# GCN layers: the slot's own row enters the sums as a second accumulated identity product on TensorE

**Profiler page.** One profiled execution on the slowest core, in us unless ns is written; L12 is line 12 of the kernel. 1 busy time (PEld: TensorE's weight loads), 2 busy tenths in 40 slices (PEclk: granted clock), 3 DMA queues, 4 the chain that ended last, 5 costly groups with the idle time before them and its releaser, 6 DMA issues.

```text
span 3301.7 us, 43000 instructions
## 1 busy us (share of the span) xinstructions
PE 1623.5 (49%) x10241; PEld 1391.1 (42%) x10241; DVE 1950.0 (59%) x3695; ACT 1170.5 (35%) x2657; POOL 2416.3 (73%) x2458
## 2 busy tenths in 40 slices
PE   3666664454545366666637566655666663000000
PEld 2665554444445255555535455544555552000000
DVE  6877785788877544444434544435777776634330
ACT  2666664444444233333313233323445442100000
POOL 6777777777777377777667777747777773777777
PEclk9999997656666577777767777767888886555555
DMA  5777774444444356666546666655777774212210
GB/s 144 223 219 210 215 219 114 140 143 140 148 137 124 107 188 202 196 202 202 171 138 214 192 200 198 204 172 177 252 236 253 247 254 146 96 65 76 66 64 19
DMA packets 291949, 554.04 MB, mean 168 GB/s; under 512 B 65759, under 2 KB 74205, under 8 KB 291838
## 3 DMA queue, kind: packets, MB, share of 16 engines
q1 hardware_dynamic: 216254, 478.05, 41.8%
q0 software_dynamic: 75584, 74.78, 11.4%
HBM read 309.38 MB, written 245.87 MB: 168 GB/s over the span
## 4 chain that ended last, share of the span: by engine, by line
POOL 42%; issue 15%; DMA 7%; DVE 3%; PE 1%; POOLq 1%; ACT 0%; SPq 0%; DVEq 0%; ACTq 0%
POOL GX L619 30%; POOL out_rows L663 11%; DMA GX<-tab_dram,ix 6%; DVE B L1556 0%; POOL G L619 0%; POOLq L663 0%; POOL ix L581 0%; DVE SS L1558 0%; DMA pre_dram<-PR 0%; DMA tab_dram<-yrow,seam_i 0%; PE ps L880 0%; PE ps L875 0%; DMA prow<-pre_dram,seam_i 0%; PE ps L929 0%; DVE SS L1442 0%
## 5 line engine op out<-in xcount | busy, mean ns | idle before, releaser
L619 POOL DMA_INDIRECT GX<-tab_dram,ix x1176 | 1186.1, 1009 | 354.1 <-issue 340.0
L619 POOL DMA_INDIRECT G<-in_x,ix x392 | 433.8, 1107 | 117.9 <-issue 116.8
L663 POOL DMA_INDIRECT out_rows<-G,ix x392 | 385.5, 983 | 167.3 <-issue 117.0
L619 POOL DMA_INDIRECT GX<-in_x,ix x392 | 380.1, 970 | 118.1 <-issue 115.3
L1554 DVE COPY B<-SS 128x64 f32<-128x64 f32 x84 | 20.6, 245 | 509.7 <-DMA GX<-tab_dram,ix 509.7
L741 PE MATMUL ps<-ident,G 128*128 128x128 f32 x1564 | 265.7, 297 | 46.6 <-DMA G<-tab_dram 26.7
L1104 ACT ACTIVATE rows_sb<-DH 128x512 f32<-128x512 f32 x196 | 122.1, 623 | 420.9 <-DVE DH L1525 420.9
L913 PE MATMUL ps<-W1b,TS 128*128 128x128 f32 (+1 forms) x782 | 134.5, 328 | 192.6 <-DVE DH L1525 192.6
L913 PE MATMUL ps<-W0b,TS 128*128 128x128 f32 (+1 forms) x782 | 132.3, 324 | 187.8 <-DVE DH L1525 187.8
L741 PEld LDWEIGHTS ps<-ident,G 128*128 128x128 f32 x1564 | 201.9, 155 | 53.5 <-issue 49.2
L741 PE MATMUL ps<-ident,PR 128*128 128x128 f32 x392 | 89.2, 397 | 268.8 <-ACT PR L1018 268.5
(11 more groups left out here) (292 smaller groups left out, 4617.8 us busy)
## 6 DMA issues: line engine op xcount, KB each, us to landing
tab_dram<-rows_sb SPq DMA_DIRECT2D x291, 256.0 KB
G<-tab_dram SPq DMA_DIRECT2D x291, 256.0 KB
tab_dram<-Y SPq DMA_DIRECT2D x84, 448.0 KB, 2.6
IN<-tab_dram SPq DMA_DIRECT2D x84, 448.0 KB
pre_dram<-PR SPq DMA_DIRECT2D x84, 448.0 KB
IN<-srcT_dram SPq DMA_DIRECT2D x98, 256.0 KB, 4.3
G<-in_x SPq DMA_DIRECT2D x97, 256.0 KB
rows_sb<-tab_dram SPq DMA_DIRECT2D x97, 256.0 KB, 4.9
```

The costliest lines, as they stand in the source:

```text
L619: nc.gpsimd.indirect_dma_start(out=buf[:, b, t, :], out_offset=None, in_=table, in_offset=bass.IndirectOffsetOnAxis(ap=ix[:, b, t:t + 1], ...
L663: nc.gpsimd.indirect_dma_start(out=out, out_offset=bass.IndirectOffsetOnAxis(ap=ix2[:, b, t:t + 1], axis=0), in_=OB[:, b, t, :], in_offset ...
```

**Old kernel.**

- median of three runs (lowest, highest): 3299.8 us (3297.88, 3303.4)
- the profiled execution: its own time, its span: 3303.79 us, 3301.7 us
- mean granted TensorE clock: 0.732
- PE busy: 1623.5 us, 49%
- DVE (VectorE) busy: 1950.0 us, 59%
- ACT (ScalarE) busy: 1170.5 us, 35%
- POOL (GpSimd) busy: 2416.3 us, 73%
- chain that ended last: POOL 42%, issue 15%, DMA 7%, DVE 3%, PE 1%
- the chain's costliest lines: POOL GX L619 30%, POOL out_rows L663 11%, DMA GX<-tab_dram,ix 6%

**Reference program.**

```python
def gat_layer(x, edge_attr, src, dst, W_node, W_edge, a_query, a_key, a_edge, bias):   # L0
    hn = (x @ W_node).reshape(n, H, D)
    he = (edge_attr @ W_edge).reshape(-1, H, DE)
    logits = leaky_relu(w_k[src] + w_q[dst] + w_e, 0.01)      # w_*: hn, he dotted with a_*
    ex = exp(logits - segment_max(logits, dst)[dst])
    attn = ex / segment_sum(ex, dst)[dst]
    return segment_sum(hn[src] * attn[:, :, None], dst).reshape(n, H * D) + bias + x

def gcn_conv(x, W, b, row, col, ew, n):                       # self loops of weight 1 are in row, col, ew
    xw = x @ W
    deg = segment_sum(ew, col)
    dis = where(deg > 0, rsqrt(deg), 0.0)
    norm = dis[row] * ew * dis[col]
    return segment_sum(xw[row] * norm[:, None], col) + b

x = layernorm(x + gat_layer(x, edge_attr_64, src, dst, ...))
h = gcn_conv(x, W0, b0, ...)
for W, b in ((W1, b1), (W2, b2)):
    h = gcn_conv(relu(h), W, b, ...)
x = layernorm(x + relu(h))                                    # 100000 nodes, 50000 edges, 64 features, float32
```

**Change tried.** ScalarE copies the scan's result to row order (`PR`), where VectorE added `XD` to it in the same step. TensorE takes `PR` and `XD` through two products with the identity, which accumulate in the same PSUM region, where it had one transpose of `PR`. The stored sums no longer hold the own row, so the seam adds `yrow` on VectorE. The waits move with the work: the scan waits for ScalarE's copy of the chunk two before, the load of `XD` waits for TensorE in all three layers.

```diff
--- before.py
+++ after.py
@@ -452,9 +452,7 @@
 
                 def load(k, b, free=None):
                     if free is not None:
-                        need(S["l_pre"], CH * l + free)
-                        if l < 2:
-                            need(S["l_tr"], (k + (CH * l - 1)) * 2)
+                        need(S["l_tr"], (k + (CH * l - 1)) * 2)
                     sp.dma_start(XD[:, b], tab_slots(l, k)).then_inc(l_in[b], 16)
                     if l < 2:
                         sp.dma_start(sdT[:, b, :], sdT_dram[bass.ds(k * C, C), :]).then_inc(l_in[b], 16)
@@ -867,8 +865,9 @@
 
                 def sums_T(b, q0, q1):
                     for q in range(q0, q1):
-                        last = tr(TR1[:, (q - q0) * P:(q - q0 + 1) * P], PR[:, b, 2 * q:2 * q + 2, :].rearrange("p t f -> p (t f)"),
-                                  ident[:, :])
+                        part, pair = TR1[:, (q - q0) * P:(q - q0 + 1) * P], slice(2 * q, 2 * q + 2)
+                        mm(part, lhsT=PR[:, b, pair, :].rearrange("p t f -> p (t f)"), rhs=ident[:, :], start=True, stop=False)
+                        last = mm(part, lhsT=XD[:, b, pair, :].rearrange("p t f -> p (t f)"), rhs=ident[:, :], start=False, stop=True)
                     last.then_inc(S["l_tr"], 1)
 
                 def bias_rows(b, c0, c1):
@@ -884,11 +883,11 @@
                 def gcn(k, b, half):
                     at = CH * l + k
                     pe.wait_ge(S["l_pre"], at + 1)
+                    pe.wait_ge(l_in[b], l * 2 * HALF + (half + 1) * (32 if l < 2 else 16))
                     since(S["l_ev"], at * 2)
                     sums_T(b, 0, 4)
                     since(S["l_y"], at)
                     if l < 2:
-                        pe.wait_ge(l_in[b], l * 2 * HALF + (half + 1) * 32)
                         bias_rows(b, 0, 512)
                         bias_rows(b, 512, W)
                     pe.wait_ge(S["l_ev"], at * 2 + 1)
@@ -1134,8 +1133,12 @@
                     fn(AS[:, :, 1:C1], same[:, bass.ds(k * C, C)].unsqueeze(1).to_broadcast([P, D, C]), ACT.Copy)
                     fn(ew_p, ew[:, bass.ds(k * C, C)], ACT.Copy).then_inc(S["flags_in"], 1)
 
-                def gcn(k, b):
+                def gcn(k, b, half):
                     at = CH * l + k
+                    act.wait_ge(S["l_scan"], at + 1)
+                    since(S["l_tr"], (at - 1) * 2)
+                    act.wait_ge(l_out[0][b], l * HALF + half * 16)
+                    fn(PR[:, b].rearrange("p t f -> p f t"), SS[:, b, 0:D, 1:C1], ACT.Copy).then_inc(S["l_pre"], 1)
                     if not isinstance(k, int) or k + 1 < CH:
                         flags(k + 1)
                     since(S["l_z"], at - 1)
@@ -1151,7 +1154,7 @@
                         for s in BEFORE[b]:
                             dense(l, j, s)
                         k = j * R4 + b
-                        gcn(k, b % 2)
+                        gcn(k, b % 2, j * 2 + b // 2)
 
                 turns(act, NB4 - 1, gcn_four)
                 gcn_four(NB4 - 1)
@@ -1555,13 +1558,10 @@
                     dve.wait_ge(S["flags_in"], at + 2)
                     tt(B[:, 0:D, 1:C1].rearrange("p f t -> p t f"), GX[:, b], repeat(ew_p, D), ALU.mult).then_inc(S["l_gfree"], 1)
                     dve.wait_ge(S["l_gfree"], at + 1)
+                    since(S["l_pre"], at - 1)
                     v.tensor_tensor_scan(SS[:, b2, 0:D].rearrange("p f t -> p (f t)"), AS.rearrange("p f t -> p (f t)"),
                                          B[:, 0:D].rearrange("p f t -> p (f t)"), 0.0, ALU.mult, ALU.add).then_inc(S["l_scan"], 1)
                     dve.wait_ge(S["l_scan"], at + 1)
-                    dve.wait_ge(l_in[b2], (l * 2 * HALF) + (half + 1) * (32 if l < 2 else 16))
-                    dve.wait_ge(l_out[0][b2], l * HALF + half * 16)
-                    since(S["l_tr"], (at - 1) * 2)
-                    tt(PR[:, b2], SS[:, b2, 0:D, 1:C1].rearrange("p f t -> p t f"), XD[:, b2], ALU.add).then_inc(S["l_pre"], 1)
 
                 def rows_of(k, b, j):
                     b2, half, cs, at = b % 2, j * 2 + b // 2, bass.ds(k * C, C), CH * l + k
@@ -1593,8 +1593,9 @@
 
                 def seam():
                     carry_sums(2 + l, SL)
+                    do(tt(su[:, :], yrow[:, :], SL[:, 2 * P:2 * P + D], ALU.add))
                     dve.wait_ge(S["s_row"], 48 + 16 * l)
-                    tt(su[:, :], prow[:, :], SL[:, 2 * P:2 * P + D], ALU.add).then_inc(S["s_mid"], 1)
+                    tt(su[:, :], prow[:, :], su[:, :], ALU.add).then_inc(S["s_mid"], 1)
                     dve.wait_ge(S["s_midT"], l + 1)
                     v.tensor_copy(prT[:, :], SL[0:D, 0:P]).then_inc(S["s_prT"], 1)
                     dve.wait_ge(S["s_mm"], l + 1)
```

**After the run.** Run time stayed within half a per cent, down by 0.46%.

| | before | with the change |
|---|---|---|
| median (runs) | 3297.95 us (6) | 3284.23 us (6) |
| lowest, highest | 3296.66, 3303.4 us | 3281.59, 3284.98 us |
| span of the profiled execution | 3301.7 us | 3283.2 us |
| mean granted TensorE clock | 0.732 | 0.769 |

The ratio to the kernel before is 0.9954, with a 95% interval from 0.9941 to 0.9966: about 15 us faster, where 60 us were forecast.

A forecast was written before the change was run, and what follows sets the result against it. The prediction took GpSimd's gathers to bound the GCN layers: 3300 - 70 (gathers no longer held) + 5 (layers' tails) + 5 (later flags in the third layer) = 3240 us, range 3222 to 3266.

The forecast's parts named there:

- GpSimd sets the pace of the GCN layers: GCN layers: GpSimd, issuing 1176 gathers one after another, busy 1186.1 us, is the bound; the other engines have slack.
- VectorE's addition holds a gather: In each of 84 chunks, VectorE's addition, reading two SBUF operands, holds one gather by about 0.85 us.
- 65 to 72 us come back: GCN layers' gathers: taking away the 84 additions returns 65 to 72 us, GpSimd being the bound.
- The layers' tails cost about 5 us: Ends of the three layers, TensorE on the path: extra products and the ScalarE copy cost about 5 us together.
- The addition in the seam: Seam between layers: the extra addition hides behind a transfer.
- Seven more products, 2.4 us for the last chunk only: Each layer's last chunk: seven more TensorE products of about 339 ns, 2.4 us a layer.
- A ScalarE copy of 0.9 us: Layers' tails: a ScalarE copy of some 0.9 us, estimated from one of the same size, replaces 1.7 us on VectorE.
- Some 5 us for the third layer, because ScalarE's flags come later: Third layer, where VectorE is busiest: flags for the next chunk, later by the copy, may give some 5 us back.
- The strongest way to end slower: Held gathers stay; copy, flags and doubled products lengthen the chunk's round until gathers wait for buffers: about 3312 us; slower: 0.04.

**Why the prediction was right about the gain and wrong about the time.**

**The main cause.** The change frees GpSimd of the 81 gathers that VectorE's addition held up, and of 63.7 us of busy time, but in the third GCN layer it puts ScalarE's copy and TensorE's accumulated products in series in a ring: dense blocks, copy, products, VectorE's last step `Y`, the next dense blocks. VectorE's addition had been done a chunk ahead, outside this ring. That layer became bound by the ring, at 19.47 us a chunk where GpSimd needs 17.8, and took 594.7 us up to the first scatter where it took 569.0 before. With the copy alone moved a chunk ahead it took 548.4 us. So the result was 15 us in place of 60.

**GpSimd sets the pace of the GCN layers: right before the change, not after it.** The chain of the third layer was almost nothing but gathers, the gaps between them and their landings (65.8, 21.8 and 12.1%). With the change gathers were 8.2% of its chain from 2210 to 2660 us.

**VectorE's addition holds a gather: right.** The prediction argued it from one gather of 2.21 us in a row of 0.95 us ones. Counted over the three layers of the trace of before, 83 gathers start during one of the 84 additions; 81 of them take over 1.05 us, 67.0 us too long together. None of the 114 that start during the product with the edge weights is held, which is as long but has an operand in PSUM, nor of the 136 during the scan. With the addition's second operand moved to PSUM (the own row left out of the sums) and its 1.7 us kept, the mean gather fell from 1009 to 954 ns and the kernel to 0.9793 of its time before. The Trainium skill, page "SBUF — State Buffer", section "Who interferes with whom", has a VectorE instruction with two SBUF inputs contend with a GpSimd instruction that reads SBUF. The trace agrees: the gather reads its indices (`ix`) from SBUF, and 81 of the 83 were held.

**65 to 72 us come back: nearly right as a sum on GpSimd, wrong as a gain of the kernel.** GpSimd's gathers took 63.7 us less: the 67.0 us of the addition, less some 3 us, as a short VectorE product of the third layer with two SBUF inputs now holds gathers for 10.1 us, where it held them for 7.1. And their stretches in the three layers shrank by 23.0, 24.0 and 16.2 us. The third's 16.2 us were more than lost again at that layer's end, which grew by 41.9 us.

**The layers' tails cost about 5 us: right in size, by luck.** The first two seams became 4.6 and 0.4 us longer. But the terms were not those of the sum: in the first tail's chain the sums took TensorE 6.6 us, mostly at its lower clock, where the transposes had taken 1.3; in the second 5.3 us, where they had taken 1.7. What offset that differs from seam to seam: the landing of the first layer's last gather is 2.4 us in the chain, where it was 4.7. And with only the addition's operand moved to PSUM, the tail's products as before, the seams were 38.8 and 37.2 us, so the seams vary by this much without the change's products. The addition in the seam was hidden, as predicted: behind it VectorE waited 6.3 us for a transfer.

**Seven more products, 2.4 us for the last chunk only: mis-sized.** The prediction took one record of 339 ns for each product, as the transposes had. In these traces a float32 product with the identity is two records on TensorE where a transpose is one: 14 products in place of 7 transposes are 28 records in place of 7. From the first of them to the layer's own products the third layer took 5.5 us a chunk on average (4.17 at the higher clock), where single transposes behind an equally late copy took 2.3. It was charged to the layer's end, but the third layer pays it in each round.

**A ScalarE copy of 0.9 us: mis-sized, and its place misread.** It took 1.71 us; the row that it was estimated from writes PSUM in another order of elements (whether that makes the difference, no run tells). More important, the addition that it replaces stood a chunk ahead of its use, and the copy does not. The prediction knew that ScalarE's order of work moves, and let it cost 5 us, by way of the flags. What it left out is the way from the dense blocks over the copy to TensorE.

**Some 5 us for the third layer, because ScalarE's flags come later: this is the step that failed.** It is 42 us at the layer's end, or 46 us measured by the run that does all the same work with the copy a chunk ahead. That run took 0.979 of the time before, 0.3% below the 0.982 that the prediction stood for. With one transpose in place of the two products (the own row left out of the sums), and the copy as late as in the changed kernel, the kernel took 0.9802. Each cost alone fits into the 17.8 us that GpSimd needs for a chunk; the two together make a round of 19.47 us. The lower clock has a part in it: TensorE waits some 3.2 us a chunk for the late copy, and its products for the sums then take 4.2 us at the granted clock 1.00, 7.2 us at 0.50 and 5.54 us on average over the layer. With the copy ahead they ran at 1.00 in every chunk. The prediction went by the engines' slack, though VectorE was busy 74% of the third layer (2250 to 2700 us); it should have summed the ring.

**The strongest way to end slower: its mechanism was half there.** It named the chunk's round growing by copy, flags and doubled products until gathers wait. The round did grow so, in one layer of three, on top of the gain and not in place of it. But the gathers hardly waited (2.7 us for landings): four buffers hid the lag until the layer's end.

What no run told apart: the copy a chunk ahead also brings the flags of VectorE earlier, and it keeps TensorE's clock up. The trace of the changed kernel speaks against the flags, since VectorE, once it had them and had scanned, waited for TensorE in 20 chunks out of some 23; a run with the flags alone moved was not made. The clock's share of the 1.7 us by which a round was too long is an estimate, 1.0 to 1.4 us (5.54 us less the 4.5 with the copy ahead, or less 4.17), and not a measurement.

**What to carry to other kernels.**

A change that relieves the bounding engine is worth only what the next ring allows: add up a whole round of the other engines, the waits in it too, with the moved work at its new place in each engine's order, and compare it with the bounding engine's new round. Work that another engine did a stage ahead should stay a stage ahead when it moves; here that choice alone was worth 1.6% of the kernel. And an engine with buffers in front of it hides a lag until its stage ends, so look at the idle time behind its last instruction and not at its waits within.

**What the runs showed of the hardware.**

- In the three GCN layers a gather of GpSimd is held only if it starts during a VectorE instruction with two SBUF inputs. In the trace of before, 61 additions began while a gather was already running; all 61 of those gathers took 0.94 or 0.95 us. A held one ends 0.85 to 0.87 us after VectorE's next instruction begins. The short normalising product of the third layer (0.70 us, two SBUF inputs) holds gathers too, 22 of the 51 that start in it, for 7.1 us in all.
- TensorE's granted clock rose with the products. The next two kernels differ in the sums' products alone; the stretch is 1150 to 1600 us, in the first layer, with each engine's busy time, the granted clock, the DMA share and GB/s. With the accumulated products, in the changed kernel:

```profile
1150.00:1600.00 450.00, 359.75 (x2248) 312.45 (x2246) 189.08 (x192) 189.45 (x304) 342.40 (x373) 0.84 0.63 207
```

  With the single transposes:

```profile
1150.00:1600.00 450.00, 345.53 (x1715) 276.78 (x1714) 188.19 (x192) 189.19 (x303) 342.28 (x373) 0.73 0.65 207
```

  TensorE was busy for 359.75 and 345.53 us of the 450, but the mean granted clock is 0.84 with the products and 0.73 with the transposes. It moves between its two levels, 1.2 and 2.4 GHz, so with the products it was at the higher one for most of the stretch. With the copy a chunk ahead TensorE was busy for 338.80 us, less than with the transposes, and the clock was 0.87. So in the first layer part of what the doubled products cost came back as a faster clock.
